# A ninth embedding table looked up by one-hot matmuls in a recommendation tower, with a shorter one-hot ring and work placed anew around the dot products

### What is the reference?

```python
e = jnp.stack([tbl_0[ids[:, 0]], ..., tbl_25[ids[:, 25]]], axis=1)   # batch 2048, 26 tables, rows of 128 f32
combined = jnp.concatenate([dense[:, None, :], e], axis=1)            # 27 vectors a sample
inter = jnp.einsum('bnd,bmd->bnm', combined, combined)                # all dot products
z = jnp.concatenate([dense, inter[:, TRIU_I, TRIU_J]], axis=1)        # 351 pairs
h = jnp.concatenate([z, dense], axis=1)                               # 607 columns
h = jnp.maximum(h @ W_top1 + b_top1, 0.0)                             # 512
h = jnp.maximum(h @ W_top2 + b_top2, 0.0)                             # 256
y = h @ W_top3
```

### Which lines change?

Table 7 joins the tables that are looked up, so 17 instead of 18 are gathered (still five banks of transposes for a tile) and there are 78 chunks instead of 68. The ring of one-hots has 11 places instead of 20. The middle id load of a unit is issued in front of the four stores of the products instead of behind them; the id buffers stay two. In a unit's first tile the fifth look-up stands behind the fifth turn; in its second tile the second layer's two parts stand each behind a turn. ScalarE and VectorE split the pairs ahead of their copies of the first tile's dots, instead of ahead of the second tile's first turn (ScalarE) and behind the copy (VectorE). In the last unit the perceptron of the unit before begins in the first tile and ends ahead of the second tile's fourth turn. The store of the last tile by ScalarE is issued in that tile's dots step.

```diff
-ONE_HOT = [1, 10, 13, 14, 15, 22, 0, 2]
+ONE_HOT = [1, 10, 13, 14, 15, 22, 0, 2, 7]
...
+ID_BUFFERS = 2
...
-ONE_HOT_RING = 20
+ONE_HOT_RING = 11
...
     elif j == 0:
-        for g in range(BANKFULS):
+
+        for g in range(BANKFULS - 1):
             yield "look up", u + 1, g
             yield "turn", u, j, g
+        yield "turn", u, j, BANKFULS - 1
+        yield "look up", u + 1, BANKFULS - 1
         yield "dots", u, j, 0
         yield "look up", u + 1, BANKFULS
         yield "dots", u, j, 1
...
-        yield "turn", u, j, 3
-        for i in range(H1_CHUNKS, HIDDEN):
-            yield "hidden", u - 1, i
-        yield "turn", u, j, 4
+        for g in range(3, BANKFULS):
+            yield "turn", u, j, g
+            yield "hidden", u - 1, H1_CHUNKS + g - 3
...
     u = LAST
-    for g in range(BANKFULS):
-        if j == 1 and g == BANKFULS - 1:
-            yield "hidden", u - 1, H1_CHUNKS
-        yield "turn", u, j, g
-        if j == 1 and g < H1_CHUNKS:
-            yield "hidden", u - 1, g
-    yield "dots", u, j, 0
-    if j == 1:
-        yield "hidden", u - 1, H1_CHUNKS + 1
-    yield "dots", u, j, 1
-    if j == 1:
-        yield "scores", u - 1
+    if j == 0:
+        for g in range(BANKFULS):
+            yield "turn", u, j, g
+            if g >= BANKFULS - 2:
+                yield "hidden", u - 1, g - (BANKFULS - 2)
+        yield "dots", u, j, 0
+        yield "hidden", u - 1, 2
+        yield "dots", u, j, 1
+    else:
+        for g in range(BANKFULS):
+            if g < 3:
+                yield "hidden", u - 1, g + 3
+            elif g == 3:
+                yield "scores", u - 1
+            yield "turn", u, j, g
+        yield "dots", u, j, 0
+        yield "dots", u, j, 1
...
             def move_unit(u):
...
+                if u + 2 < UNITS:
+                    load_ids((u + 2) * ID_GROUPS + 1)
                 for s in range(SAMPLES_PER_GROUP):
                     sp.dma_start(products_store[:, :, s, :], prods[quadrant(s), :, :]).then_inc(prods_stored, 16)
-                if u + 2 < UNITS:
-                    load_ids((u + 2) * ID_GROUPS + 1)
...
                         elif kind == "turn":
-                            if u >= 1 and j == 1 and x[2] == 0:
+                            if (u, j, x[2]) == (LAST, 0, BANKFULS - 2):
                                 split_pairs(u - 1)
                             turn_out(*x)
                         elif kind == "dots":
                             if x[2] == 0:
+                                if 1 <= u < LAST and j == 0:
+                                    split_pairs(u - 1)
                                 dots_out(u, j)
                                 if u == 0 and j == 0:
                                     split_w1()
-                        elif kind == "hidden":
-                            hidden_out((kind, *x), x[1], slice(0, UNIT))
-                            if u == LAST and x[1] == HIDDEN - 1:
+                            elif (u, j) == (LAST, 1):
                                 last_tile_out(act)
                                 act.wait_ge(pairs_landed, LAST * LOADS)
                                 store_last(act, 1, ACT_PART, last_stored[1])
+                        elif kind == "hidden":
+                            hidden_out((kind, *x), x[1], slice(0, UNIT))
...
-                            dots_out(u, j)
                             if u >= 1 and j == 0:
                                 split_pairs(u - 1)
+                            dots_out(u, j)
```

More of the change, by code:

```diff
@@ L265, in dlrm_tower @@
         row_number = sb("row_number", [P, len(chunk_kinds), max_chunks])
-        ids_spread = sb("ids_spread", [P, 2, PER_ID_GROUP, UNIT], I32)
+        ids_spread = sb("ids_spread", [P, ID_BUFFERS, PER_ID_GROUP, UNIT], I32)
         one_hot = sb("one_hot", [P, ONE_HOT_RING, UNIT], F32R)
@@ L324, in dlrm_tower @@
         row_number_done = sem("row_number_done")
-        spread_landed = [sem(f"spread_landed{q}") for q in range(2)]
+        spread_landed = [sem(f"spread_landed{q}") for q in range(ID_BUFFERS)]
         one_hot_ready = sem("one_hot_ready")
@@ L450, in load_ids @@
             def load_ids(n):
-                if n >= 2:
-                    sp.wait_ge(one_hot_ready, made_for[n - 2])
+                if n >= ID_BUFFERS:
+                    sp.wait_ge(one_hot_ready, made_for[n - ID_BUFFERS])
                 u, first = n // ID_GROUPS, n % ID_GROUPS * PER_ID_GROUP
@@ L456, in load_ids @@
                 sp.dma_start(
-                    ids_spread[:, n % 2, :here, :].rearrange("p k x -> p (k x)"),
+                    ids_spread[:, n % ID_BUFFERS, :here, :].rearrange("p k x -> p (k x)"),
                     one_hot_ids[u : u + 1, first * UNIT : (first + here) * UNIT].partition_broadcast(P),
-                ).then_inc(spread_landed[n % 2], 16)
+                ).then_inc(spread_landed[n % ID_BUFFERS], 16)
             def load_dense(u):
@@ L688, in one_hots @@
                 n = u * ID_GROUPS + k // PER_ID_GROUP
-                dve.wait_ge(spread_landed[n % 2], (n // 2 + 1) * 16)
+                dve.wait_ge(spread_landed[n % ID_BUFFERS], (n // ID_BUFFERS + 1) * 16)
                 for c in range(chunks_of[k]):
@@ L694, in one_hots @@
                     nc.vector.tensor_scalar(
-                        one_hot[:r, i % ONE_HOT_RING, :], ids_spread[:r, n % 2, k % PER_ID_GROUP, :],
+                        one_hot[:r, i % ONE_HOT_RING, :], ids_spread[:r, n % ID_BUFFERS, k % PER_ID_GROUP, :],
                         row_number[:r, kind, c : c + 1], None, ALU.is_equal,
```

### Where does the old version spend its time?

How to read it: one execution, slowest core, us unless ns; L and a number is a source line. 1 busy time by engine, 2 the same in 40 slices (tenths; PEclk the granted TensorE clock), 3 DMA queues, 4 the chain that set the end, 5 groups by cost and what they waited for, 6 DMA issues and landing times.

```text
span 422.5 us, 13976 instructions
## 1 busy us (share of the span) xinstructions
PE 336.6 (80%) x6088; PEld 309.2 (73%) x6088; DVE 198.1 (47%) x583; ACT 167.9 (40%) x322; POOL 278.9 (66%) x298
## 2 busy tenths in 40 slices
PE   0777498998889589868889688868889588867887
PEld 0766487897778578768779578758779577756887
DVE  1676659898605645158505646149415453001000
ACT  2253551254444235243444336243353234453422
POOL 6777777777777777777777777777577774730010
PEclk9988889999999899998999899998999799986999
DMA  6454563562324523273324523263314621245120
GB/s 167 166 181 176 183 195 95 129 173 66 105 54 113 163 54 106 53 186 90 108 53 115 162 53 101 59 172 104 97 44 96 181 55 43 58 105 129 30 42 15
DMA packets 47488, 45.13 MB, mean 107 GB/s; under 512 B 31916, under 2 KB 37763, under 8 KB 47428
## 3 DMA queue, kind: packets, MB, share of 16 engines
q1 hardware_dynamic: 37266, 25.11, 20.8%
q0 software_dynamic: 9312, 19.00, 17.4%
q10 hardware_dynamic: 850, 0.15, 0.2%
HBM read 38.24 MB, written 5.98 MB: 105 GB/s over the span
## 4 chain that ended last, share of the span: by engine, by line
PE 59%; DMA 19%; SPq 6%; DVE 5%; ACT 5%; issue 4%; ACTq 0%; DVEq 0%
PE acc L769 13%; PE dots L803 12%; PE acc L770 11%; PE acc L829 8%; DMA E<-table_in 7%; PE acc L845 7%; DMA ids_spread<-one_hot_ids_in 6%; SPq L489 6%; DMA late_stages<-table_in 4%; PE turned L783 4%; PE acc L821 2%; ACT E L585 2%; DVE one_hot L694 2%; DVE pairs_lo L717 2%; PE acc L879 1%
## 5 line engine op out<-in xcount | busy, mean ns | idle before, releaser
L435 POOL DMA_INDIRECT rows<-table_in,ids_all x288 | 276.5, 960 | 97.0 <-issue 81.1
L769 PE MATMUL acc<-one_hot,table_hi 125*128 125x256 f32 x544 | 152.6, 315 | 47.0 <-DVE one_hot L694 46.8
L694 DVE TENSOR_SCALAR one_hot<-ids_spread,row_number 125x256 fp32r<-125x256 int32 x544 | 169.7, 387 | 28.7 <-DMA ids_spread<-one_hot_ids_in 28.7
L769 PEld LDWEIGHTS acc<-one_hot,table_hi 125*128 125x128 f32 x544 | 113.7, 209 | 54.1 <-issue 36.8
L770 PE MATMUL acc<-one_hot,table_lo 125*128 125x256 f32 x544 | 144.2, 298 | 0.0
L770 PEld LDWEIGHTS acc<-one_hot,table_lo 125*128 125x128 f32 x544 | 114.0, 210 | 0.0
L585 ACT COPY E<-acc 128x128 f32<-128x128 f32 x128 | 41.0, 430 | 117.2 <-PE acc L770 117.2
L599 ACT COPY E<-turned 128x512 f32<-128x512 f32 (+1 forms) x80 | 84.6, 1087 | 0.8 <-PE turned L783 0.8
L803 PE MATMUL dots<-E 128*27 128x27 f32 x4096 | 54.7, 195 | 20.7 <-issue 9.7
L726 DVE COPY prods<-dots 128x432 f32<-128x432 f32 x16 | 9.7, 606 | 130.3 <-PE dots L803 130.3
L803 PEld LDWEIGHTS dots<-E 128*27 128x27 f32 x4096 | 45.2, 106 | 32.1 <-issue 18.7
(11 more groups left out here) (40 smaller groups left out, 155.3 us busy)
## 6 DMA issues: line engine op xcount, KB each, us to landing
ids_spread<-one_hot_ids_in SPq DMA_DIRECT2D x16, 384.0 KB
products_scratch<-prods SPq DMA_DIRECT2D x28, 182.2 KB
rows<-table_in,ids_all POOLq DMA_INDIRECT x288
E<-table_in SPq DMA_DIRECT2D x5, 500.0 KB
ids_spread<-one_hot_ids_in SPq DMA_DIRECT2D x8, 256.0 KB
pairs_t<-products_scratch SPq DMA_DIRECT2D x14, 117.0 KB
late_stages<-table_in SPq DMA_DIRECT2D x2, 625.0 KB
rows<-dense_in SPq DMA_DIRECT2D x8, 128.0 KB
```

The source lines that it names most:

```text
L435: pool.indirect_dma_start(out=rows[:, j, n, :], out_offset=None, in_=tables[f], in_offset=bass.IndirectOffsetOnAxis(ap=ids_all[:, col : co ...
L694: nc.vector.tensor_scalar(one_hot[:r, i % ONE_HOT_RING, :], ids_spread[:r, n % 2, k % PER_ID_GROUP, :], row_number[:r, kind, c : c + 1], N ...
L769: nc.tensor.matmul(bank[:, :UNIT], table_hi[:r, c0 + c, :], hot, start=(c == 0), stop=False)
```

### What were the times without the change?

| | before |
|---|---|
| median of 3 runs (lowest to highest) | 421.34 us (419.54 to 422.53) |
| the profiled execution's own time | 424.27 us |
| its span | 422.5 us |
| mean granted TensorE clock | 0.947 |
| busy: TensorE matmul / GpSimd / VectorE / ScalarE | 336.6 / 278.9 / 198.1 / 167.9 us |
| chain that ended last: TensorE / DMA / SyncE's queue | 59% / 19% / 6% |

### What did the forecast say?

GpSimd and TensorE were taken to bound the stretch, nearly tied. Middle units -21 us, the ninth table's start +9.5 and the last unit +2 summed to about -10 us: 411 us predicted, range 400 to 422.

### Did it help?

The edit saved 3.4% of the run time.

| | before | after |
|---|---|---|
| median (lowest to highest), 4 runs each | 420.95 us (419.54 to 422.53) | 406.47 us (405.14 to 409.13) |
| ratio, 95% interval | | 0.9663 (0.9602 to 0.9723) |
| profiled span | 422.5 us | 404.4 us |
| mean granted TensorE clock | 0.947 | 0.954 |
| busy: TensorE matmul / GpSimd / VectorE / ScalarE | 336.6 / 278.9 / 198.1 / 167.9 us | 345.2 / 274.8 / 221.1 / 172.1 us |

The kernel is 3.4% faster, though it gives TensorE and VectorE more to do. The costliest groups of the kernel after (columns as in the earlier trace rows) show the trade: 16 gathers less, 80 one-hots and 160 look-up matmuls more.

A forecast was written before the change was run, and what follows sets the result against it.

The forecast's parts named there:

- TensorE's two waits in each middle unit: Middle unit: TensorE's 4.5 us wait for one-hots and 1.6 us for late-split pairs both go, 6.1 us.
- A middle unit gains 3.6 us net: Middle units: after the added look-up, GpSimd limits at about 42.3 us, so 3.6 us gained a unit, 21 us in six.
- the 3.8 us that the prediction's own terms give: Middle unit on TensorE: 6.1 us of waits removed, a 2.56 us look-up added less about 0.3 us of transposes.
- The ninth table costs once: Start: ten more chunks add about 7 us of transfers and 2.5 us for the first extra look-up, 9.5 us.
- the 2.3 that the prediction counts for the look-up less two transposes: Each unit on TensorE: one ten-chunk look-up, 2.56 us, is added and two transposes, about 0.3 us, are saved.
- The last unit's first dots stand behind the pairs: End of the kernel: the last unit's first dots now come behind the pairs, costing about 2 us.
- The other side, 434 us: One-hot ring: halved, it gives VectorE too little lead, the 4.5 us wait stays elsewhere, about 434 us; slower given 0.14.

### Why was the prediction right, and where its terms were off?

The forecast was 411 us with a range of 400 to 422, faster; 406.47 us was measured. The main cause is the id load in front of the four stores of the products: moved alone in the kernel before it gave 398.06 us, a ratio of 0.9416, and moved back alone in the kernel after it gave 430.79 us (one run). All the rest of the change, with the last unit's steps left as before, added nothing to it: 399.32 us, a ratio of 0.9437, with intervals that overlap. Below, "five units" are those between the copies of unit 0's scores and of unit 5's.

*TensorE's two waits in each middle unit, 4.5 us for one-hots and 1.6 us for pairs, will go.* Right. In the five units they were 20.9 and 7.8 us before; 0.2 us and nothing are left.

*A middle unit gains 3.6 us net, 21 us in six, because GpSimd's gathers are the next limit at 42.3 us.* This is the step that failed most: five units gained 34.8 us, 7.0 each, and a unit takes 41.4 us. Three things were missing. First, GpSimd is a limit for a unit only once its lead is used up. It works ahead of TensorE, and while it issued 34 gathers in 42.5 us (1.25 us from start to start) TensorE used its lead up by 1.1 us a unit; its last gather still started at 361.0 us, 18 us ahead of the last transposes at 379.5. The kernel after without the ninth table shows what comes when the lead is gone: at 36 gathers, 45 us, its five units took 38.7, 38.7, 41.2, 45.5 and 45.2 us, and TensorE waited for gathered rows from the third on. Second, the wait for the one-hots had a price behind it: the matmuls went on at the lower clock level for 3.1 us, 1.5 us of them lost. The granted clock of a middle unit rose from 0.96 to 1.00. Third, a wait of 1.1 us a unit for E ahead of the dots went too, where the fifth turn now stands ahead of a look-up. With the 3.8 us that the prediction's own terms give, these two make 6.4 of the 7.0 us. The Trainium skill, TensorE: Matmul & The Clock Gate, section "HAM oscillation — how this bites in real kernels", describes a loop in which each wait for a transfer makes the next stretch start at the lower clock. The five waits of this kernel, each followed by matmuls 0.21 us apart instead of 0.11, agree with it.

*The ninth table costs once, 7 us of transfers and 2.5 us of look-ups, 9.5 us.* The transfers were right: the last table landed at 56.1 instead of 48.9 us, though unit 0's dots were done only 4.8 us later. That the start became 7.95 us longer, near the 9.5, is luck, for it is the net of two. With the order of the steps kept the same, the ninth table makes the start 12.5 us longer (130.29 to 142.78 us with the old order, 125.40 to 137.93 with the new), and the new order, to which the prediction gave no part in the start, takes some 5 us back. What the transfers and what the look-ups have of the 12.5 us was not taken apart. Added with the short ring to the kernel that has the id load in front, the table made 422.45 us out of 398.06: 24 us, of which the profiled spans put 12.5 in the start and 10.4 in the five units; the 2.1 us a unit are near the 2.3 that the prediction counts for the look-up less two transposes. The new order of the middle units, with the earlier split of the pairs, takes 23 us back (399.32 us with both and the old last unit): by the spans 5.8 in the start and 3.2 in each of the five units. Taken out of the whole change, the table leaves 398.24 us, 8 us less, though there the gathers already hold the end.

*The last unit's first dots stand behind the pairs, about 2 us.* The mechanism was right, the size was not: the end became 8.8 us longer, and with the old order of the last unit alone the kernel took 399.32 us instead of 406.47, its end 7.9 us shorter. From the split pairs of unit 6 to the last dots it took 17.6 us before and 25.1 after: some 3 us are the first tile's dots, which TensorE made only behind the pairs although it had stood 12 us for them; the rest (the lower clock, the scores and two turns between) was not taken apart. The products' way to DRAM and back, from unit 6's last dots to the split pairs, is 2 us longer too, 17.4 instead of 15.5, but with the old order it is 17.3, so the order is not its cause; that the gathers still under way then slow the transfers is not shown.

*The other side, 434 us: the shorter ring leaves VectorE too little lead, so the wait stays in another place.* It didn't happen in the middle units: VectorE waited 37.3 us for TensorE there because the ring was full, TensorE 0.2 us for VectorE. With eight tables the ring of 11 was run too, in the kernel of 398.24 us; nine tables with a ring of 20 were not tried, so the ring's own price beside the ninth table stays open.

The total came out nearer than its terms by luck, because two of them were off on opposite sides: 14 us more gain in the middle, about 7 us more loss at the end.

### What carries over to other kernels?

Order the issues of one queue by who waits for them: a load that the critical engine needs soon goes in front of stores that nobody needs as soon. The Trainium skill, DMA: Bandwidth & Descriptors, section "Rules for kernel authors", says to issue a transfer early and wait for it late. The runs agree: 4.2 to 6.3 us of other issues ahead of one load in each unit were worth 26 us of the kernel (424.28 to 398.06 us with the load alone moved). When several edits are made at once, take them apart: the one moved load gave more than the whole change, the ninth table with its ring cost 24 us and the new last unit 7 us, and the new order of the middle units gave 23 back. And an engine that runs ahead needs two sums: its pace for a unit says what a unit will take only after its lead is gone.

### What did the runs show of the hardware?

GpSimd's pace of 45 us for 36 gathers was no floor for a unit while it was ahead: units of 38.7 us stood beside units of 45.2 to 45.5 us in one execution, those in which TensorE waited for gathered rows. Two kernels of which one issues 16 gathers more, and which differ in the last unit's steps too, ended alike (398.24 and 399.32 us): in the first TensorE waited for gathered rows, in the second not at all.

A wait of TensorE can cost more than its length: 4.54 us of standing still were followed by 3.12 us at the lower clock level. At 12.1 us of waiting in the last unit it was again so: the first matmuls behind it follow each other every 0.21 us. Waits of 1.6 and 1.1 us had no such price: the kernel with the id load alone moved had both in each of its five units, and the granted clock stayed at 1.00 there.

An id load issued behind four stores took 1.3 to 1.5 us of SyncE's queue in the five units of the kernel before, and 0.33 to 0.34 us in front of them in those of the kernel after; why was not looked into.
